# Mamba-style block and mixture of experts: one memory plan by zones, eight shared blocks ahead of the expert tiles, gates applied in the tiles

### What does this kernel compute?

```python
x = x + attn(layernorm(x))        # x: (8, 1024, 128); attn: in-projection, causal conv of 4, selective scan (16 states), out-projection
x = x + ffn(layernorm(x))         # n = layernorm(x) is ffn's input

# ffn(n)
shared_enc = (gelu(n @ sW1 + sb1) @ sW2 + sb2)            # every token, hidden 512
weights = softmax(n @ gW + gb)                            # 15 experts
topv, topi = top_k(weights, 3)
gated = (one_hot(topi, 15) * topv[..., None]).sum(-2)
router_out = gelu(n @ rW1[e] + rb1[e]) @ rW2[e] + rb2[e]  # hidden 256
return shared_enc + sum_e(gated[e] * router_out[e]) + n
```

### What was edited?

Two numbers change: the shared blocks ahead of the tiles go from 6 to 8, and the sums of twelve blocks (`NQP`) are formed ahead of the tiles. The single switch of memory between the two parts becomes a set of zones, in which tensors of the second part lie over those of the first that are no longer used, so that loads of the second part can begin zone by zone. The end of the first part (batches 6 and 7) leaves the pipeline loop and is written out for each engine, with three shared blocks between its instructions. The gate travels with each row in `dslot` (column P + 1) and is applied in the tile: ACT forms gate times bias, DVE multiplies and adds. `combine` has three wide additions. The sum of `x1`, the normalised row and the bias is made by itself (`presum`), and DVE adds the shared result straight from PSUM (`shared_sum`), in place of a copy by ACT.

```diff
-XW_ = P + 1
+XW_ = P + 2
-NQE = 6
-STEPS = range(-3, NB + 2)
+NQE = 8
+NQP = 12
+QX = 4
+STEPS = range(-3, NB - 1)
...
+        *XWB, WS, XTT, BG = zone([(f"XW{k}", [P, TOPK, C, XW_]) for k in range(2)],
+                                 [("WS", [P, WN, NWE]), ("XTT", [P, 4, P]), ("BG", [P, 4, P])])
...
         def s_slot(f):
-            return (WD[1][:, 0:512], WD[1][:, 512:], WD[0][:, 512:], PMW[:, 512:])[f]
+            return WD[1][:, f % 2 * 512:f % 2 * 512 + 512]
+        def d_slot(q):
+            return SM[:].rearrange("p (c e) -> p c e", e=P) if q.c % 2 else PA
...
@@ sync @@
-            expert_weights()
-            shared_start()
-            for c in range(QD, NQE):
-                shared_in(Tile(0, c, QD))
+            shared_weights()
+            sp.wait_ge(d_st, 16 * 2)
+            for c in range(2):
+                shared_in(c)
+            store_x1(NB - 2)
...
+            for c in range(2, QX):
+                shared_in(c)
+            store_xn(NB - 2)
+            store(NB - 2)
...
+            first_sums()
+            shared_in(4)
+            sums_in(4)
+            sums_in(5)
+            store_x1(NB - 1)
+            expert_weights(0)
+            store_xn(NB - 1)
+            expert_weights(1)
+            store(NB - 1)
+            shared_in(5)
+            sums_in(6)
+            sums_in(7)
+            expert_weights(2)
+            sums_in(8)
+            shared_in(6)
             sp.wait_ge(v_tab, 1)
             for e in range(NX):
+                if e == 5:
+                    shared_in(7)
                 at = sp.value_load(TTAIL[0:1, e:e + 1], min_val=0, max_val=NX * REG - P)
                 sp.dma_start(dslot[bass.ds(at, P)], zt[:]).then_inc(d_tail, 16)
-            for c in range(NQE):
-                sums_in(Tile(0, c, QD))
+            sums_in(9)
+            sums_in(10)
+            sums_in(11)
+            sp.wait_ge(d_st, 16 * NB)
+            for c in range(NQE, NQE + QX - 1):
+                shared_in(c)
...
+            def rows_and_sums(j, left):
+                rows(j)
...
+                if j.c > 20 and j.c % 10 == 0 and NQP + j.c // 10 - 3 < NQ:
+                    sums_in(NQP + j.c // 10 - 3)
@@ gpsimd @@
                 once(g, v_ids, m)
-                once(g, a_xw, m)
+                once(g, v_gk, m)
+                once(g, xw, m)
@@ scalar @@
                 if has(s - 1):
+                    gates(s - 1)
                     copies(s - 1)
...
+            m, b = NB - 2, NB - 1
+            normalised2(m)
+            x2t(m)
+            qmask(b)
+            gates(m)
+            copies(m)
+            a.wait_ge(d_sw, 16 * 3)
+            shared(0)
+            table()
+            root2(b)
+            shared(1, (0, 1))
+            x2t(b)
+            shared(1, (2, 3))
+            shared(2, (0, 1))
+            table()
+            gates(b)
+            copies(b)
...
+            shared(2, (2, 3))
+            for c in range(3, NQE):
+                shared(c)
...
             def hidden(j, left):
...
                 x.then_inc(a_g, 1)
+                wait(a, v_y, j.at(1, -3))
+                a.activation(BG[:, j.c % 4], WS[:, j.c % WN, F + FH:F + FH + P], ACT.Copy, scale=XS[j.c % UN][:, P + 1:P + 2]).then_inc(a_bg, 1)
                 if left > 3:
                     turned(j.next(3))
@@ vector @@
+            def presum(c):
+                v.wait_ge(d_aq[c % QD], 32 * (c // QD + 1))
+                v.tensor_tensor(YSH[:, c], AQ[c % QD][:], BQ[c % QD][:], ALU.add).then_inc(v_cs, 1)
+                v.wait_ge(v_cs, c + 1)
+                v.tensor_tensor(YSH[:, c], YSH[:, c], sb2[:].unsqueeze(1).broadcast_to([P, T, P]), ALU.add).then_inc(v_pre, 1)
+
+            def shared_sum(c):
+                v.wait_ge(p_s2, c + 1)
+                v.wait_ge(v_pre, c + 1)
+                v.tensor_tensor(YSH[:, c], d_slot(Tile(0, c, QD))[:], YSH[:, c], ALU.add).then_inc(v_ysh, 1)
...
+            gate(m, 0)
+            gate_z(m, 0)
+            tok_m(b)
+            row_ids(m)
+            x1(m)
+            ln2(m)
+            merge_a(b, 0)
+            ln2_scale(m)
+            merge_p(b, 0)
+            merge_q(b, 0)
+            merge_a(b, 1)
+            merge_p(b, 1)
+            merge_q(b, 1)
+            top_a(m)
+            top_b(m)
+            top_c(m)
+            slots(m)
+            gate(b, 0)
+            gate_z(b, 0)
+            gate(b, 1)
+            gate_z(b, 1)
+            presum(0)
+            presum(1)
+            row_ids(b)
+            x1(b)
+            ln2(b)
+            ln2_scale(b)
+            normalised2(b)
+            shared_sum(0)
+            presum(2)
+            presum(3)
+            presum(4)
+            top_a(b)
+            top_b(b)
+            slots(b)
+            top_c(b)
...
-            link(v.tensor_tensor(CMP, starts[:, 0:NX].unsqueeze(1).broadcast_to([1, NT, NX]), ti, ALU.is_le))
-            link(v.tensor_reduce(TF[:, 0], CMP, AX.X, ALU.add))
-            link(v.tensor_tensor(CMP, CMP, tiles[:, 0:NX].unsqueeze(1).broadcast_to([1, NT, NX]), ALU.mult))
-            link(v.tensor_reduce(TF[:, 1], CMP, AX.X, ALU.add))
+            link(v.tensor_tensor(CMP[:], starts[:, 0:NX].unsqueeze(1).broadcast_to([1, NT, NX]), ti, ALU.is_le))
+            shared_sum(1)
+            link(v.tensor_reduce(TF[:, 0], CMP[:], AX.X, ALU.add))
+            presum(5)
+            link(v.tensor_tensor(CMP[:], CMP[:], tiles[:, 0:NX].unsqueeze(1).broadcast_to([1, NT, NX]), ALU.mult))
+            shared_sum(2)
+            link(v.tensor_reduce(TF[:, 1], CMP[:], AX.X, ALU.add))
...
-            for c in range(NQE):
-                block_sum(Tile(0, c, QD))
+            shared_sum(3)
+            presum(6)
+            presum(7)
+            shared_sum(4)
+            presum(8)
+            shared_sum(5)
+            for c in range(9, NQP):
+                presum(c)
+            shared_sum(6)
...
             def give(j):
                 v.wait_ge(p_2, j.at(1, 1))
+                v.wait_ge(a_bg, j.at(1, 1))
                 wait(v, d_ys[j.c % WN], j.prior(WN, 16))
-                v.tensor_tensor(YT[j.c % WN][:], o_slot(j), WS[j.c % WN][:, F + FH:F + FH + P], ALU.add).then_inc(v_y, 1)
+                v.scalar_tensor_tensor(YT[j.c % WN][:], o_slot(j), XS[j.c % UN][:, P + 1:P + 2], BG[:, j.c % 4], ALU.mult, ALU.add).then_inc(v_y, 1)
...
             def combine(q):
...
-                for r in range(TOPK):
-                    for t in range(T):
-                        so_far = YSH[:, q.index(), t] if r == 0 else YO[:, t]
-                        x = v.scalar_tensor_tensor(YO[:, t], YQ[k][:, r, t], GK[:, b, r, c * T + t:c * T + t + 1], so_far, ALU.mult, ALU.add)
...
+                v.tensor_tensor(Y[:, 0], Y[:, 0], Y[:, 1], ALU.add).then_inc(v_cq, 1)
+                v.wait_ge(v_ysh, q.c + 1)
+                v.tensor_tensor(Y[:, 2], Y[:, 2], YSH[:, q.c], ALU.add).then_inc(v_cq, 1)
...
+                v.tensor_tensor(OQ[q.c % 2][:], Y[:, 0], Y[:, 2], ALU.add).then_inc(v_q, 1)
@@ tensor @@
+            m, b = NB - 2, NB - 1
+            ranks(m - 1)
+            ys(m, 1)
+            ys(m, 0)
+            states(b)
+            outp(m)
+            levels_a(b, 0)
+            levels_m(b, 0, 0)
+            levels_m(b, 0, 1)
+            levels_a(b, 1)
+            levels_m(b, 1, 0)
+            x2t(m)
+            levels_m(b, 1, 1)
+            logits(m)
+            ys(b, 0)
+            ranks(m)
+            ys(b, 1)
+            t.wait_ge(d_sw, 16 * 3)
+            once(t, v_gate[0], m)
+            s_up(0)
+            outp(b)
+            s_up(1, (0, 1))
+            once(t, v_ma[1], b)
+            s_down(0)
+            x2t(b)
+            s_up(1, (2, 3))
+            logits(b)
+            s_up(2, (0, 1))
+            once(t, v_pos, m)
+            s_down(1)
+            ranks(b)
+            s_up(2, (2, 3))
...
+            for c in range(3, NQE):
+                s_up(c)
+                s_down(c - 1)
+            s_down(NQE - 1)
...
-            t.wait_ge(v_y, NT)
-            s_up(Tile(0, NQE, QD))
-            for c in range(NQE, NQ):
-                block(Tile(0, c, QD), NQ - c)
+            t.wait_ge(a_g, NT)
+            s_up(NQE)
+            for c in range(NQE + 1, NQ):
+                s_up(c)
+                s_down(c - 1)
+            s_down(NQ - 1)
```

More of the change, by code:

```diff
@@ L1 @@
+import math
 from contextlib import ExitStack
@@ L109, in build, with zone @@
     with ctx:
-        stack = [ctx]
         def sb(name, shape, dt=FP32):
-            return stack[0].enter_context(nc.sbuf_tensor(name, shape, dt))
+            return ctx.enter_context(nc.sbuf_tensor(name, shape, dt))
+        def zone(*sets):
+            size = lambda specs: sum(4 * math.prod(spec[1][1:]) for spec in specs)
+            tensors = []
+            for specs in sets[:-1]:
+                with ExitStack() as place:
+                    tensors += [place.enter_context(nc.sbuf_tensor(name, shape, FP32)) for name, shape in specs]
```

(169 more changed lines are left out.)

163 lines of the change are left out of this document (69 added, 94 removed).

### What does the profiler show before the change?

One profiled execution on the slowest core, in us unless ns is written; L12 is line 12 of the kernel. 1 busy time (PEld: TensorE's weight loads), 2 busy tenths in 40 slices (PEclk: granted clock), 3 DMA queues, 4 the chain that ended last, 5 costly groups with the idle time before them and its releaser, 6 DMA issues.

```text
span 811.4 us, 17016 instructions
## 1 busy us (share of the span) xinstructions
PE 698.4 (86%) x4606; PEld 560.6 (69%) x4606; DVE 572.7 (71%) x1786; ACT 488.6 (60%) x1217; POOL 398.7 (49%) x402
## 2 busy tenths in 40 slices
PE   3889989898989999864299799999999999999990
PEld 1657777777777777663167788888877777767770
DVE  4677989898989797763814556655665555527998
ACT  5596959788787776633153466666666666644430
POOL 0000027373737374777670477777777777740000
PEclk9699999999999999987599899999999999999995
DMA  7310123332322323225735233333333333459992
GB/s 190 78 53 27 53 92 101 105 98 80 100 81 85 99 84 100 86 92 181 296 119 188 80 91 103 97 112 103 98 100 106 102 100 99 149 195 306 330 286 64
DMA packets 118239, 99.61 MB, mean 123 GB/s; under 512 B 14814, under 2 KB 103011, under 8 KB 118018
## 3 DMA queue, kind: packets, MB, share of 16 engines
q1 hardware_dynamic: 105410, 73.23, 30.7%
q0 software_dynamic: 12736, 25.30, 8.9%
HBM read 54.51 MB, written 44.87 MB: 122 GB/s over the span
## 4 chain that ended last, share of the span: by engine, by line
PE 44%; DVE 18%; issue 14%; POOL 8%; ACT 8%; DMA 5%; SPq 2%; DVEq 0%; ACTq 0%; POOLq 0%
POOL dy L415 8%; PE PMW L1313 5%; DVE OQ L1043 5%; DVE CA L732 4%; PE WD L1305 4%; PE WD L1215 3%; PE WD L1086 3%; PE PA L1223 3%; PE SM L1096 3%; PE PMW L1183 2%; DMA XQB<-dx2t 2%; PE PA L1305 2%; ACT XN L479 2%; PE PMW L1172 2%; PE SM L1305 2%
## 5 line engine op out<-in xcount | busy, mean ns | idle before, releaser
L408 POOL DMA_INDIRECT dslot<-XW,PU x192 | 196.3, 1022 | 231.0 <-DVE PU L887 174.9
L415 POOL DMA_INDIRECT dy<-YT,XS x206 | 202.3, 982 | 92.6 <-issue 51.8
L1011 DVE COPY WS<-WE 128x642 f32 x206 | 105.5, 512 | 96.1 <-issue 96.1
L1313 PE MATMUL PMW<-WS,HT 128*128 128x128 f32 x824 | 126.3, 276 | 0.0
L648 ACT ACTIVATE XTT<-WD 128x128 f32<-128x128 f32 x206 | 57.0, 277 | 101.6 <-PE WD L1297 101.6
L1313 PEld LDWEIGHTS PMW<-WS,HT 128*128 128x128 f32 x824 | 109.4, 193 | 0.2 <-ACT HT L655 0.2
L1305 PE MATMUL WD<-XTT,WS 128*128 128x128 f32 x416 | 71.1, 295 | 9.7 <-issue 2.6
L1305 PEld LDWEIGHTS WD<-XTT,WS 128*128 128x128 f32 x416 | 55.0, 193 | 28.4 <-issue 24.7
L1017 DVE TENSOR_TENSOR YT<-PMW,WS 128x128 f32<-128x128 f32 x206 | 59.6, 289 | 13.2 <-PE PMW L1313 8.6
L655 ACT ACTIVATE HT<-WD,WS 128x128 f32<-128x128 f32 x208 | 64.4, 366 | 3.6 <-PE WD L1305 3.6
L732 DVE SCALAR_TENSOR_TENSOR CA<-WD,conv_w,CA 128x1023 f32<-128x1023 f32 (+2 forms) x48 | 61.2, 1280 | 7.0 <-ACT CA L441 5.7
(11 more groups left out here) (167 smaller groups left out, 1463.0 us busy)
## 6 DMA issues: line engine op xcount, KB each, us to landing
XS<-dslot SPq DMA_DIRECT2D x206, 64.5 KB, 1.9
YQ<-dy SPq DMA_DIRECT2D x48, 256.0 KB, 4.2
WE<-in_we_dram SPq DMA_DIRECT2D x1, 4815.0 KB, 18.3
XL<-in_x_dram SPq DMA_DIRECT2D x8, 512.0 KB, 4.5
XR<-in_x_dram SPq DMA_DIRECT2D x8, 512.0 KB, 5.8
dx<-X SPq DMA_DIRECT2D x8, 512.0 KB
dxn<-XW SPq DMA_DIRECT2D x8, 512.0 KB, 3.6
dx2t<-X2T SPq DMA_DIRECT2D x8, 512.0 KB, 3.7
```

The source lines that it names most:

```text
L408: g.indirect_dma_start(dslot.ap(), bass.IndirectOffsetOnAxis(ap=PU[m % 2][:, k, t:t + 1], axis=0), XWB[m % 2][:, k, t, :], None).then_inc( ...
L415: g.indirect_dma_start(dy.ap(), bass.IndirectOffsetOnAxis(ap=XS[j.c % UN][:, P:].bitcast(U32), axis=0), YT[j.c % WN][:], None, bounds_chec ...
L1011: v.tensor_copy(WS[j.c % WN][:], WE[:, e]).then_inc(v_ws, 1)
L1313: x = t.matmul(o_slot(j), HT[j.c % 4][:, h], WS[j.c % WN][:, F + FH + P + h * P:F + FH + P + (h + 1) * P], start=(h == 0), stop=(h == FH - 1))
```

### How long did it take before?

| what | value |
|---|---|
| time, median of 2 (lowest to highest) | 813.07 us (811.55 to 814.58) |
| profiled execution: its own time, its span | 813.15 us, 811.4 us |
| busy share of the span: PE, DVE, ACT, POOL | 86%, 71%, 60%, 49% |
| 300 to 380 us: PE, DVE busy | 57.43, 54.09 us |
| 380 to 400 us: PE busy, mean DMA share | 4.76 us, 0.98 |
| 600 to 700 us (tiles): PE, DVE, ACT, POOL busy | 93.54, 59.04, 61.10, 76.21 us |
| 760 to 812 us: PE, DVE busy | 30.23, 47.44 us |

### Did it help?

Run time went down by 5.1%.

The changed kernel takes 771.95 us (771.02 to 772.88, 2 runs) against 813.07 us: ratio 0.9494, 95% interval 0.9404 to 0.9585. A second job with the same kernel gave 771.13 us and 0.9504 (0.9463 to 0.9545).

A forecast was written before the change was run, and what follows sets the result against it. It took VectorE's sums, with TensorE's later blocks waiting for them, to bound the tiles' start, and DMA queues the end. Start gain 21, ScalarE copy 2, end gain 32: 813 - 21 + 2 - 32 = 762 us, 746 to 783 in 8 of 10 cases.

The forecast's parts named there:

- The start: Ahead of the tiles: the 17.8 us wait goes, first tile near 428 us, a gain of 21 us.
- the named bound: At the first tile: VectorE's sums, about 11 us after the tile tables, with TensorE's later blocks waiting for them; near 428 us.
- GpSimd's dispatches a bound behind that: Ahead of the tiles: the last batch's 24 dispatches on GpSimd bound the start to about 422 us.
- the last batch's chain: Ahead of the tiles: the chain of the last batch itself gains little, perhaps 2 us.
- The tiles: From first take to last issue: 262 us, 1.27 us each, close to GpSimd's own pace; only 2 us added.
- ScalarE's added gate-times-bias copy: In the tiles: some 0.28 us, should fit into ScalarE's idle time; 2 us added.
- its strongest rival: In every tile's ring: the added ScalarE copy fully exposed, 206 x 0.28 = 57 us, giving 819 us; no separate chance given.
- the term that was mis-sized: Behind the last issue of a result: 68 us where before it was 100, a gain of 32 us.
- the DMA queues, 59 us: At the end: 16.8 MB of results and output and 1 MB of rows at 301 GB/s, after a 6.1 us flush.

### Why was the prediction right in size and wrong in two steps?

**The main cause.** Two waits were taken away. The kernel takes 771.95 us in place of 813.07 because the expert tiles begin 22.9 us earlier (first result issued at 432.1 in place of 455.0 us) and because the part behind the last result takes 66.5 in place of 88.8 us, 22.3 us less; the tiles themselves lost 3.0 us. Ahead of the tiles, TensorE's shared blocks and VectorE's sums no longer end last; GpSimd's dispatches do. Behind them, VectorE's narrow additions no longer fill the time. The prediction was 762 us, with a range of 746 to 783.

**The start: the size was right, the named bound was wrong.** The prediction said that the first tile would wait for VectorE's sums and TensorE's later blocks, near 428 us, a gain of 21, and called GpSimd's dispatches a bound behind that, near 422. It came to 22.9 us, but through the dispatches. In the changed kernel the last dispatch ended at 420.1 us and landed at 422.0 us; then come the reading of the tile table, the first rows and the first matmuls, and the first result is issued 12.0 us behind the last dispatch. Of the gain, 15.3 us are POOL's idle time between its last dispatch and its first result (27.3 to 12.0 us), and 7.7 are dispatches that end earlier.

With six shared blocks ahead of the tiles in place of eight, and their rows loaded in time, TensorE stood idle for 16.1 us before the first tile, and the first result still came 11.1 us after the last dispatch. So the two more ahead cost less than 1 us of start time. The bound that the prediction named was near all the same: TensorE was done with its eighth block 2.4 us before the first tile's rows came. VectorE's sums were not in the way: waits of 3.1 and 2.5 us for TensorE stood between them, and the first tile's weights, which the prediction put near 428 us, were taken at 420.4 us.

The 7.7 us by which the dispatches ended earlier were given as perhaps 2 us. The prediction had the last batch's chain too long: POOL's wait for the last batch's row numbers, 5.4 us before, is gone (it waits 1.5 us there, for the rows themselves). At the first dispatch of the sixth batch POOL was 2.8 us ahead, at that of the last batch 7.3 us. Executions of the same first part differ by up to 9 us here, so the size is uncertain.

**In the old order the same two blocks were no gain.** The kernel before with eight shared blocks ahead of the tiles in place of six, and nothing else changed, took 825.13 us, 1.5% more: its first result came 14.7 us later and its end shrank by just 4.4 us. So the number of blocks alone is not the gain; the new order ahead of the tiles makes them free. Which part of that order does it was not isolated: blocks placed in the gaps of the last batches, memory that comes free zone by zone, or rows for the sums that are loaded earlier. The last may count: in the kernel before VectorE waited 24.7 us for the rows of its first sum, and only 2.5 us for the result of TensorE's last block.

**Why dispatches bound the start.** Most take 0.96 us, and each follows the last by 0.30 us. Timeline of POOL, changed kernel:

```profile
351.82 0.96 POOL L465 DMA_INDIRECT dslot<-XW,PU  x1 [1.11 <-DVE PU L951]
...
382.16 1.13 POOL L465 DMA_INDIRECT dslot<-XW,PU  x1 [0.30 <-issue]
384.78 0.96 POOL L465 DMA_INDIRECT dslot<-XW,PU  x1 [1.49 <-DVE XW L936]
```

The two last batches need 48 of them, from 351.8 to 420.1 us. POOL waited 1.1 us for others just before these 68 us and 1.5 us in them, so the three shared blocks between the last batches can have held it up by little. Four of the dispatches took 1.3 to 3.4 us; why, the trace does not show. The pace of a dispatch itself was not varied in a run.

**The tiles.** The prediction allowed 2 us for ScalarE's added gate-times-bias copy, and its strongest rival gave 57 us for it, 0.28 us for each of 206 tiles. First to last result took 267.6 us before and 270.6 us after. The copy took 0.41 us and not 0.28, ScalarE's busy time rose to 83 in 100 us, and POOL mostly kept issuing a result every 1.28 us. The mechanism was right and the size off by 1 us. By the profile 2.7 of the 3 us lie in POOL's own 206 issues, which took 205.0 us in place of 202.3; what lengthened them was not isolated: two executions of the old tiles took 267.6 and 269.9 us, six of the new ones 268.0 to 271.5.

**The end: the term that was mis-sized.** The prediction gave 32 us here, from 100 us before to 68 after. The 68 was near (66.5 measured), the 100 was not. It took the row of the chain at 711.4 us, a transfer of a result, as the last issue of a result. But the chain of waits leaves POOL there and goes on over that transfer to VectorE, while POOL issued eight more results and ended at 722.6 us. The stretch before was 88.8 us, the gain 22.3. So 10 us of the forecast gain did not exist, which is the miss of 762 against 772. The same reading made the tiles 262 us long where they took 273 from the first take of weights to the last result.

**What the 22.3 us are made of.** Runs give a path from one kernel to the other. Eight shared blocks ahead in place of six, in the kernel before: 88.8 to 84.4 us. From there to the changed kernel with a narrow combine, which has eight blocks behind the tiles as well: 74.5 us, 9.9 less; what differs is above all that the sums of `x1`, the normalised row and the bias are formed ahead and during the tiles, and that the shared result is added straight from PSUM. This step is a difference of two kernels and not one edit, so its cause is argued and not shown. From twelve narrow multiply-adds to three wide additions: 74.5 to 66.5 us, 8.0 less (6.9 against a second execution, with 67.6 us), and with the narrow form the whole kernel took 777.78 in place of 772 us.

**What bounds the end now.** The prediction said the DMA queues, 59 us. In the changed kernel they were full for 61 us, with 17.4 MB at 285 GB/s, but the chain ran through a stall: TensorE waited 6.7 us for the rows of shared block 12, which SyncE asks for only behind the loads of results and a store that waits. With those rows asked for earlier the wait fell to 0.9 us, the stretch from 66.5 to 63.2 us, and VectorE's waits for stores rose from 6.8 to 17.6 us. By these waits the transfers are the next bound, 3 to 4 us behind; no run varied them.

### What carries over to other kernels?

A row of the chain of waits shows the releaser on the path, not the last instruction of its kind: take the end of a stage from the timeline of the engine that closes it, and check it against the count of its instructions. Work moved into a gap is free only while another engine holds the gap open; the same two blocks ahead of the tiles cost 12 us in one order and saved 3 to 5 in the other. When a block moves across a stage, its loads move with it in the issuing engine's order: left at their old places, the loads made a ring that cost 42 us.

### What did the runs show of the hardware that was not expected?

Executions of the same first part differed by up to 9 us in when the last dispatch ended (416.9 to 425.5 us), with a mean granted clock of 0.99 and 0.97 over the first 400 us at the two ends of that spread. The first 40 us alone do not tell it: at 0.91 there, one still ended at 417.7 us.

A stall of TensorE costs more than its length. With six shared blocks ahead and their rows loaded late, the first eight matmuls of 512 columns behind a wait of 6.75 us took 6.50 us, against 3.79 us without a wait; the granted clock from 772.0 to 778.5 us was 0.57. Behind a wait of 3.87 us they took 6.26 us, behind one of 8.03 us 5.38 us, so the cost did not grow with the wait.
